# All token tiles and the first keys and queries loaded ahead of the context, with new orders on every engine

### What does this kernel compute?

```python
# x (4, 512, 512), ctx_1024 (4, 512, 256), all float32
x = x + attention(layernorm(x), w_qkv, w_out, b_out)       # 16 heads of 32, softmax in 4 blocks of 128 keys
# cross step
query = einsum('bnc,dc->bnd', ctx_1024, Wq) + bq
key   = einsum('bnc,dc->bnd', ctx_1024, Wk) + bk
x = x + einsum('bln,bmn->blm', layernorm(x), softmax(query @ key.T))
# 8 experts of width 512, experts 0 and 1 with low-rank additions of rank 64
h = layernorm(x)
gate, up = einsum('btd,edf->ebtf', h, Wg), einsum('btd,edf->ebtf', h, Wu)
gate[:2] += h @ Ga @ Gb;  up[:2] += h @ Ua @ Ub
mid = silu(gate) * up
out = einsum('ebtf,efd->ebtd', mid, Wd);  out[:2] += mid @ Da @ Db
x = x + einsum('bte,ebtd->btd', router_weights(h, Wr, temperature), out)
```

### What was edited?

It changes the order of calls in the lists of the DMA queue and of GpSimd, ScalarE, VectorE and TensorE, up to expert slice 7. No helper, no buffer and no loop changes. The list of loads now has all four token tiles, the first keys and the first queries ahead of the context, and the values right behind it; the parts of the first two expert units come in another order. TensorE turns all four token tiles first, then makes queries 0 and keys 0, and then the context products, with the scores of unit 0 between them. The other lists are re-ordered around that, and the turns, fixes, projections and expert slices 0 to 7 are interleaved in a new way. Of the diff, the lists of loads and of TensorE are shown, and the first parts of those of ScalarE and VectorE; hunks with further moves on ScalarE, VectorE and GpSimd are left out.

```diff
@@ -250,38 +250,38 @@
             load_tokens(0)
             load_tokens(1)
             load_identity()
+            load_tokens(2)
+            load_keys(0)
+            load_tokens(3)
+            load_queries(0)
             load_context_weight(1)
             load_context()
             load_context_weight(0)
-            load_temperature()
-            load_tokens(2)
-            load_tokens(3)
-            load_queries(0)
-            load_context_bias(0)
-            load_keys(0)
-            load_router()
-            load_queries(1)
+            load_values()
             load_keys(1)
             load_context_bias(1)
-            load_values()
+            load_context_bias(0)
+            load_queries(1)
+            load_queries(3)
             load_output_bias()
+            load_part(1, 0)
+            load_keys(2)
             load_queries(2)
-            load_keys(2)
-            load_factors(0, 1)
+            load_factors(0, 2)
+            load_output_projection()
+            load_part(0, 1)
             load_part(0, 2)
-            load_part(0, 1)
-            load_output_projection()
+            load_part(1, 2)
             load_factors(0, 0)
             load_keys(3)
-            load_factors(0, 2)
-            load_queries(3)
-            load_part(1, 2)
+            load_part(0, 0)
+            load_factors(0, 1)
             load_part(1, 1)
-            load_part(0, 0)
-            load_part(1, 0)
+            load_factors(1, 1)
             load_factors(1, 0)
+            load_router()
+            load_temperature()
             load_factors(1, 2)
-            load_factors(1, 1)
...
@@ -541,65 +541,65 @@
             act.wait_ge(eps_set, 1)
             inverse_deviation(0, 0, (var_made, 1), rstd_made)
             inverse_deviation(1, 1, (var_made, 2), rstd_made)
+            inverse_deviation(2, 2, (var_made, 3), rstd_made)
+            keys_weight_high(0)
             xT_high(0)
-            xT_high(1)
-            inverse_deviation(2, 2, (var_made, 3), rstd_made)
             inverse_deviation(3, 3, (var_made, 4), rstd_made)
             queries_weight_high(0)
-            keys_weight_high(0)
+            xT_high(1)
             xT_high(2)
             xT_high(3)
+            queries_out(0, 5)
+            keys_out(0, 4)
+            values_weight_high(0)
+            keys_weight_high(1)
+            values_weight_high(1)
             context_out(0, 6)
             context_out(1, 7)
-            keys_weight_high(1)
-            queries_out(0, 5)
             queries_weight_high(1)
-            keys_out(0, 4)
-            values_weight_high(0)
-            values_weight_high(1)
-            values_weight_high(2)
-            keys_out(1, 6)
-            queries_weight_high(2)
-            values_weight_high(3)
-            queries_out(1, 7)
             exponentials(0, 0)
             exponentials(0, 1)
             exponentials(0, 2)
+            keys_out(1, 6)
             exponentials(0, 3)
+            values_weight_high(2)
+            gains(0)
...
@@ -958,58 +958,58 @@
             ln_in(0)
             ln_in(1)
             norm_in(0)
+            ln_in(2)
             norm_in(1)
-            xT_low(0)
-            ln_in(2)
+            norm_in(2)
             ln_in(3)
-            norm_in(2)
+            keys_weight_low(0)
             norm_in(3)
             queries_weight_low(0)
+            xT_low(0)
             xT_low(1)
-            keys_weight_low(0)
             xT_low(2)
             xT_low(3)
+            queries_low(0, 5)
             keys_low(0, 4)
-            queries_low(0, 5)
-            values_weight_low(0)
+            maxima(0, 0)
             values_weight_low(1)
-            keys_low(1, 6)
-            maxima(0, 0)
-            queries_low(1, 7)
             maxima(0, 1)
             differences(0)
+            values_weight_low(0)
+            keys_low(1, 6)
             block_sums(0, 0)
+            queries_low(1, 7)
             block_sums(0, 1)
-            values_out(0, 6)
             coefficients(0)
             maxima(1, 0)
+            values_out(0, 6)
             values_out(1, 7)
             maxima(1, 1)
-            keys_low(2, 6)
             block_sums(1, 0)
             block_sums(1, 1)
             differences(1)
+            keys_low(2, 6)
...
@@ -1323,20 +1323,21 @@
             pe.wait_ge(ident_landed, 16)
             turn_row(0)
             turn_row(1)
-            context(0, 6)
-            context(1, 7)
             turn_row(2)
             turn_row(3)
             queries_high(0, 5)
             queries_low(0, 5)
             keys(0, 4, first)
             keys(0, 4, second)
+            context(0, 6)
+            scores(0)
+            context(1, 7)
             pe.wait_ge(cqk_made, 1)
             keys(1, 6, first)
             keys(1, 6, second)
-            scores(0)
             pe.wait_ge(cqk_made, 2)
             queries(1, 7)
+            scores(1)
             pe.wait_ge(kT_made, 2)
             pe.wait_ge(kT_lo_made, 2)
             values(0, 6, first)
@@ -1345,20 +1346,19 @@
             values(1, 7, first)
             values(0, 6, second)
             values(1, 7, second)
-            scores(1)
+            turn_weighed(0, 0)
+            turn_weighed(0, 1)
             pe.wait_ge(v_made, 1)
             keys(2, 6, first)
             keys(2, 6, second)
             pe.wait_ge(v_made, 2)
             queries(2, 7)
-            turn_weighed(0, 0)
-            turn_weighed(0, 1)
+            turn_weighed(0, 2)
+            turn_weighed(0, 3)
+            scores(2)
             pe.wait_ge(kT_made, 3)
             pe.wait_ge(kT_lo_made, 3)
             values(2, 6, first)
-            turn_weighed(0, 2)
-            turn_weighed(0, 3)
-            scores(2)
             values(2, 6, second)
             pe.wait_ge(qT_made, 3)
             pe.wait_ge(qT_lo_made, 3)
@@ -1367,18 +1367,18 @@
             pe.wait_ge(v_made, 3)
             energies(0, 6)
             weigh_values(0)
+            turn_weighed(1, 0)
+            turn_weighed(1, 1)
             pe.wait_ge(v_made, 4)
             energies(1, 7)
-            turn_weighed(1, 0)
-            turn_weighed(1, 1)
             turn_weighed(1, 2)
             turn_weighed(1, 3)
             scores(3)
-            weigh_values(1)
             pe.wait_ge(e_exp_made, 1)
             keys(3, 6, first)
+            turn_weighed(2, 0)
+            weigh_values(1)
             keys(3, 6, second)
-            turn_weighed(2, 0)
             turn_weighed(2, 1)
             pe.wait_ge(e_exp_made, 2)
             queries(3, 7)
@@ -1410,11 +1410,11 @@
             scores(5)
             pe.wait_ge(fixed, 1)
             fix(1, 6)
+            turn_weighed(4, 0)
             weigh_values(3)
-            turn_weighed(4, 0)
-            turn_weighed(4, 1)
             pe.wait_ge(fixed, 2)
             fix(2, 6)
+            turn_weighed(4, 1)
             turn_weighed(4, 2)
             pe.wait_ge(fixed, 3)
             fix(3, 6)
...
@@ -1469,14 +1469,14 @@
             fix(7, 6)
             pe.wait_ge(exp_made, HG * NUNIT)
             fix(8, 2)
+            pe.wait_ge(exp_made, HG * NUNIT)
+            second_residual(1, 1)
             pe.wait_ge(pT_made, HG * NUNIT)
             turn_own1(1, 4)
-            pe.wait_ge(exp_made, HG * NUNIT)
-            second_residual(1, 1)
+            pe.wait_ge(fixed, 8)
+            fix(9, 6)
             cross(1, 1, first)
             cross(1, 1, second)
-            pe.wait_ge(fixed, 8)
-            fix(9, 6)
             pe.wait_ge(fixed, 9)
             fix(10, 2)
             pe.wait_ge(fixed, 10)
@@ -1485,12 +1485,12 @@
             turn_own(1, 5)
             pe.wait_ge(x1_made[1], 1)
             tokens_high(0, 0)
+            pe.wait_ge(x2_made[1], 1)
+            tokens_high(1, 0)
             pe.wait_ge(fixed, 12)
             router()
-            pe.wait_ge(x2_made[1], 1)
-            tokens_high(1, 0)
+            tokens_low(0, 0)
             turn_logits()
-            tokens_low(0, 0)
             tokens_low(1, 0)
             pe.wait_ge(fixed, 11)
             tokens_high(0, 1)
@@ -1499,43 +1499,43 @@
             tokens_low(0, 1)
             tokens_low(1, 1)
             tokens_high(2, 0)
+            tokens_high(3, 0)
             tokens_low(2, 0)
-            tokens_high(3, 0)
             tokens_low(3, 0)
-            tokens_high(4, 0)
-            tokens_high(5, 0)
-            tokens_low(4, 0)
-            tokens_low(5, 0)
-            tokens_high(2, 1)
-            tokens_low(2, 1)
             pe.wait_ge(own1_made, 2)
             down_tile(0, 0)
-            down_tile(1, 0)
-            tokens_high(3, 1)
-            tokens_low(3, 1)
-            down_tile(2, 0)
             pe.wait_ge(own_hi_made, 2)
             pe.wait_ge(own_lo_made, 2)
             down_tile(0, 1)
+            tokens_high(2, 1)
+            down_tile(1, 0)
+            tokens_low(2, 1)
+            tokens_high(3, 1)
+            tokens_low(3, 1)
```

(194 more changed lines are left out.)

### Where does the old version spend its time?

The page is one execution under the profiler, slowest core; times in us unless marked ns, Lnnn a source line. Parts: engine busy times, 40 slices in busy tenths (PEclk is TensorE's granted clock), DMA queues, the critical chain, the costliest instruction groups (busy, mean ns, idle before and its releaser), DMA issues.

```text
span 263.7 us, 4732 instructions; the slowest of 8 cores (262.2 to 263.7 us)
## 1 busy us (share of the span) xinstructions
PE 245.3 (93%) x1778; PEld 200.1 (76%) x1778; DVE 160.8 (61%) x290; ACT 138.4 (52%) x260; POOL 130.5 (49%) x91
## 2 busy tenths in 40 slices
PE   0799999999988899998999999999999999999994
PEld 0467887585654556455999999999999999999993
DVE  3464988899989997357753265764526434364342
ACT  3267557778775877324436235656454555444320
POOL 0007565746466579670065619766655546473000
PEclk9999999999999999999999999999999999999999
DMA  5999999000003460662007419587866677560002
GB/s 153 265 244 226 289 217 285 13 0 2 2 10 71 101 140 2 179 223 80 0 2 188 131 37 279 167 243 236 236 155 163 179 228 217 128 214 3 0 0 80
DMA packets 28326, 35.51 MB, mean 135 GB/s; under 512 B 2448, under 2 KB 19472, under 8 KB 28304
## 3 DMA queue, kind: packets, MB, share of 16 engines
q1 hardware_dynamic: 28304, 35.22, 49.2%
HBM read 34.69 MB, written 0.52 MB: 134 GB/s over the span
## 4 chain that ended last, share of the span: by engine, by line
PE 85%; DVE 6%; ACT 3%; DMA 3%; issue 1%; SPq 1%; DVEq 0%
PE banks L1305 12%; PE banks L1295 12%; PE banks L1296 12%; PE banks L58 7%; PE banks L59 7%; PE banks L60 7%; PE banks L1201 4%; PE banks L1240 3%; PE banks L1258 3%; DMA cw<-wqT 3%; PE banks L1161 3%; PE banks L1212 2%; PE banks L1226 2%; DVE raw L820 2%; PE banks L1124 2%; PE banks L1125 1%
## 5 line engine op out<-in xcount | busy, mean ns | idle before, releaser
L337 POOL TENSOR_TENSOR wlo<-raw,whi 128x1024 fp32r<-128x1024 f32 x34 | 82.2, 2429 | 64.8 <-ACT whi L510 64.8
L1295 PE MATMUL banks<-own_both,whi 128*128 128x256 f32 x256 | 63.9, 283 | 0.7 <-issue 0.7
L1296 PE MATMUL banks<-own_both,wlo 128*128 128x256 f32 x256 | 64.0, 283 | 0.0
L510 ACT ACTIVATE whi<-raw 128x1024 fp32r<-128x1024 f32 x48 | 50.1, 1053 | 8.0 <-DMA raw<-Wg 7.4
L1295 PEld LDWEIGHTS banks<-own_both,whi 128*128 128x128 f32 x256 | 48.9, 191 | 2.1 <-issue 0.9
L1296 PEld LDWEIGHTS banks<-own_both,wlo 128*128 128x128 f32 x256 | 49.0, 192 | 1.0
L322 POOL TENSOR_TENSOR e_tiles<-e_tiles,coef 128x512 f32<-128x512 f32 x32 | 32.4, 1040 | 20.5 <-DVE coef L800 20.5
L1305 PE MATMUL banks<-own_both,whi 128*128 128x256 f32 x256 | 40.6, 283 | 0.0
L951 DVE TENSOR_TENSOR banks<-banks,e_tiles 128x256 f32<-128x256 f32 x32 | 13.7, 431 | 41.2 <-PE banks L1305 41.2
L1305 PEld LDWEIGHTS banks<-own_both,whi 128*128 128x128 f32 x256 | 35.1, 192 | 0.1
L532 ACT ACTIVATE e_tiles<-banks 128x256 f32<-128x256 f32 x32 | 12.0, 382 | 32.5 <-PE banks L1305 30.4
(11 more groups left out here) (159 smaller groups left out, 366.0 us busy)
## 6 DMA issues: line engine op xcount, KB each, us to landing
raw<-Wd SPq DMA_DIRECT2D x16, 512.0 KB, 5.2
raw<-Wu SPq DMA_DIRECT2D x16, 512.0 KB, 7.7
raw<-Wg SPq DMA_DIRECT2D x16, 512.0 KB, 6.9
xall<-x SPq DMA_DIRECT2D x4, 256.0 KB, 5.3
w_q<-wq SPq DMA_DIRECT2D x4, 256.0 KB, 10.3
w_k<-wk SPq DMA_DIRECT2D x4, 256.0 KB, 10.5
w_v<-wvT SPq DMA_DIRECT2D x1, 1024.0 KB, 10.2
w_o<-w_outT SPq DMA_DIRECT2D x1, 1024.0 KB, 16.0
```

The source lines that it names most:

```text
L337: pool.tensor_tensor(unit_part(wlo[u % 3], m), raw_part(u, m), unit_part(whi[u % 3], m).bitcast(F32), ALU.subtract)\
L510: act.activation(unit_part(whi[u % 3], m), raw_part(u, m), ACT.Copy).then_inc(hi_made[m], 1)
L1295: pe.matmul(bank[2 * m + s % 2][:, 0:OWN], hi[:, k, :], own_hi[:, k, :], start=k == 0, stop=False)
L1296: pe.matmul(bank[2 * m + s % 2][:, 0:OWN], lo[:, k, :], own_hi[:, k, :], start=False, stop=False)
```

### How long did it take before?

| | before |
|---|---|
| median of the timed runs | 265.66 us |
| profiled execution, its own time | 265.47 us |
| span of the profiled execution, slowest core | 263.7 us (cores: 262.2 to 263.7) |
| TensorE (PE) busy | 245.3 us, 93% |
| VectorE (DVE) busy | 160.8 us, 61% |
| ScalarE (ACT) busy | 138.4 us, 52% |
| GpSimd (POOL) busy | 130.5 us, 49% |
| DMA | 35.51 MB, mean 135 GB/s |
| chain that ended last | PE 85%, DVE 6%, ACT 3%, DMA 3% |

### What did the forecast say?

The prediction took TensorE, busy 93% of the span, to bound the kernel. From 265.7 us it took 0.75 for the start and 1.75 for idle time won back in the middle, giving 263.2 us, range 259.3 to 267.0.

### Faster or slower?

About level: a run takes 0.32% less time than it did.

The changed kernel takes 265.27 us (median of 43 runs, against 265.77 us of 42 runs of the kernel before, run beside it). The ratio of the two is 0.9968, with a 95% interval of 0.9955 to 0.9982: 0.85 us less, or 0.3%. The ratio leaves out executions in which some cores ran at a lower clock, which the medians include. The forecast was 2.5 us less.

A forecast was written before the change was run, and what follows sets the result against it.

The forecast's parts named there:

- Expert slices 0 to 7: The expert stretch behind 125 us: claimed to be full on TensorE and to stay as it was.
- The start is worth 0 to 1.5 us.: Kernel start: queries 0 begin near 11.2 us; the work done at 21.93 us then ends at 22.1 or 20.6 us.
- The better case: Kernel start: turns of the four token tiles raise TensorE's rate sooner, half the loss goes, work ends at 20.6 us.
- About 3 us are lost to a low rate; I take this loss to stay.: Kernel start: TensorE's low rate costs about 3 us, and falls on whatever it does first.
- The scores of unit 0 come 4 us earlier, and a head start gives something back.: Unit 0 scores, begun at 24.67 us, come about 4 us earlier, with VectorE's maxima and sums; helps the middle.
- The new interleaving may give back 1 to 2.5 us of the 6.5 us of idle.: From 56 to 125 us: a head start and the new interleaving give back 1 to 2.5 us of TensorE's idle.
- The sum.: Whole kernel: 265.7 - 0.75 (start) - 1.75 (idle in the middle) = 263.2 us.
- The way to a slower kernel: Start: VectorE's eight weight and token halves hold queries 0 beyond 14 us, giving 268 us; slower by over 2%: chance 0.06.

### Why was the prediction wrong?

**The outcome and its cause.** The change made the kernel 0.85 us faster (ratio 0.9968). All of it, and more, comes from the new orders behind the start: the kernel before with these alone took 1.12 ± 0.24 us less than before, and with the new start alone it took 0.33 ± 0.20 us more (both by a fit of the cores' spans against their mean granted clock). The traces have the gain between 59 and 120 us. There TensorE waited three times for VectorE's additions of the low-rank products (0.8, 0.6 and 0.5 us), and in the changed kernel it does not; with other waits lost and won, it waits 1.4 us less. With VectorE's and TensorE's calls around these additions put back, the three waits returned, and the kernel took 2.9 us more than the changed one. As other waits grew too in that run, it shows what took the three waits away and not what they are worth by themselves. Expert slices 0 to 7, which the forecast took to stay as they were, gave back 0.34 us by the traces; which call does that was not tried.

**"The start is worth 0 to 1.5 us."** Wrong, and this is the step that failed first: the start was worth nothing or slightly less. The forecast had queries 0 begin at 11.2 us, after which TensorE would need 4.2 + 3.7 us of work and lose 3 us to its low rate. It named the normalising of the four token tiles and the low half of the weights as what queries 0 wait for, and left out the time of the turns in between. The last tile landed at 9.27 us, was normalised by 11.35, and its four turns took 1.12 us at the low rate, so that queries 0 had TensorE from 12.5 us on. The low half of the weights was ready at 12.0 and held nothing. Queries 0 and keys 0 then took 6.4 us, 0.8 less than the forecast's 7.2, and the same work ended at 22.6 us instead of 21.93. The better case that the forecast allowed for, the turns raising the rate sooner, did not come: queries 0 still ran at the low rate.

**"About 3 us are lost to a low rate; I take this loss to stay."** Right, in the mechanism and nearly in the size. With dropped products on TensorE from 1.5 us on, the context took 3.70 us instead of 6.73 and queries 0 took 0.12 us a pass instead of 0.21. The loss moved from the context to what now comes first, and was 2.7 us there: 2.2 in queries 0 and keys 0 (6.4 us against 4.2) and 0.5 in the turns ahead of them (1.12 us against 0.66). The profile prints a granted clock of 1.00 in this stretch, while the passes run at the lower of the clock's two levels (1.2 and 2.4 GHz) by their durations. The Trainium skill, "TensorE: Matmul & The Clock Gate", section "Part 1: The HAM clock gate", says that the array stands at 1.2 GHz by default and that activity releases it; the traces agree, 0.84 us for a pass of the context that later takes 0.43 to 0.46, and full speed at once behind the dropped products.

**"The scores of unit 0 come 4 us earlier, and a head start gives something back."** The scores came 4.2 us earlier, as forecast, and this was worth nothing. From 17 to 56 us TensorE is busy 39.00 of 39 us in the changed kernel, and was busy 38.66 before: whatever is put first there only puts other work off. The lead was 5.3 us at unit 1, 1.1 at unit 2 and 0.1 at unit 4, and the new start without the other new orders won no time (+0.33 us). The forecast took an earlier point of one chain for an earlier state of the engine that bounds the kernel.

**"The new interleaving may give back 1 to 2.5 us of the 6.5 us of idle."** Right for the interleaving alone: idle time from 56 to 125 us fell from 6.5 to 5.0 us, and the new orders behind the start won 1.12 us without the new start. The forecast took 1.75 us, with a share for the head start that did not exist.

**The sum.** -0.75 and -1.75 were forecast; +0.3 and -1.1 came (at the scores of unit 4 the two traces are 0.12 us apart, so the start may as well count as nothing). The way to a slower kernel that the forecast named, queries 0 held beyond 14 us by VectorE's list, did not come about: VectorE normalised the last tile as soon as its deviation was there, and at the start TensorE waited for no half of the weights.

### What carries over to other kernels?

Where the bounding engine is full, don't count an earlier start of one chain as a gain: compare the two orders at a place behind which the same work is left, and look at the idle time on both sides of it. To forecast when a first product can begin, follow the chain from the landing of the last input through every step up to it: here normalising and turning took 3.25 us from the landing on, and the time of the turning had been left out. Here the gain lay in single waits: list what the bounding engine waits for in the stretch that has idle time, and move the other engine's call that ends each wait. Half an order taken from one list and half from another can be worse than both (+2.3 us here, where either whole order was better).

### What did the runs show of the hardware?

In these traces TensorE's low rate at the start is paid once, by whatever it does first, and products whose results are dropped can pay it: 6 of 128x256 in float32 ahead of the first turn, and 5 in the gaps between the turns, took 1.35 us off the changed kernel by the fit. How long it is paid differs by core within one execution: the same eight passes of the context took 5.2 us on one core and 6.7 us on another, against 3.7 us at full rate. The granted clock that the profile prints does not show this stretch: it reads 1.00 where passes take 0.21 us that later take 0.12.

On the three chips of the experiments the clock was granted below 1.00 for part of most executions, with 272.6 to 278.8 us for the kernel that takes 265.8 us beside the changed one at a clock near 1.00. By the fits a mean clock that is lower by 0.01 costs 1.3 to 1.5 us there, 0.5% of the span, where TensorE is busy for 93% of it.
